# A decoder layer on one core: who makes the bias of the softmax exponential, VectorE or ScalarE

## The chip, the core and the metric

The kernel runs on one core of a Trainium2 chip. The core has five engines with a program each: TensorE (PE in the profile, its weight loads PEld), VectorE (DVE), ScalarE (ACT), GpSimd (POOL) and SyncE (SP), which issues the DMAs. The engines meet through semaphores: an instruction can wait for a semaphore to reach a value and can raise one when it is done. The metric is the device time of one execution in microseconds (us). The median of three runs of the kernel before is 2336.15 us (2335.95 to 2338.48).

## The reference

One pre-norm decoder layer over 4 sequences of 1024 tokens with 1024 features, in three parts, each with a residual: causal self-attention, a product with a context matrix in emulated 8-bit floats, and an expert-choice mixture of 16 experts. The change lies in the first part alone:

```python
q = (einsum('bld,ed->ble', x, wq) + bq)          # 16 heads of 64
k = (einsum('bld,ed->ble', x, wk) + bk)          # 2 heads, tiled to 16
v = (einsum('bld,ed->ble', x, wv) + bv)
attn = einsum('bhqd,bhkd->bhqk', q, k) * HEAD_DIM ** -0.5
attn = where(tril, attn, -inf)
attn = softmax(attn, axis=-1)
out = einsum('bhqk,bhkd->bhqd', attn, v)
x = x + einsum('ble,de->bld', out, wo)           # x was normalised before wq, wk, wv
x = x + xattn(layernorm(x), ctx, mask)
x = x + ffn(layernorm(x), router_w, router_b, expert_w, expert_b)
```

## The kernel before

Every product of the attention is done with fp32 values split into two fp16 parts, so a product is three matmuls. The attention goes tile by tile: a tile is 128 query rows of one sequence, 8 tiles to a sequence, 32 in all. Tile `i` of a sequence sees `(i + 1) * 128` keys. In the four narrow tiles (`i < NARROW`) a unit of work is a pair of heads, in the four wide tiles it is one head, which makes 96 units a sequence and 384 in all. `unit_of(g)` gives the tile and the place in it of unit `g`, `heads_at(g)` how many heads are done with it.

For each unit four things are done. `unit_scores` (PE, L740 to L743) writes the scores into PSUM. `row_max` (DVE, L1416 and L1418) takes the negated row maximum `negmax`, and makes of it the bias of the exponential, `ebias = negmax * CEXP + ln(1024)`. `exponentials` (ACT, L1050) writes `prob = exp(CEXP * score + ebias)` and sums it along the row (a second instruction, ACTIVATION_READ_ACCUMULATOR). Then `prob` is transposed: PE writes it block by block to PSUM (L771 in narrow tiles, L775 in wide ones), ACT copies the high fp16 part out (`prob_high`, L1059 and L1064) and DVE takes the low part (`prob_low`, L1427 and L1433). PE multiplies that with the values (L783 to L785), and ACT takes the result out and divides it by the row sum (`evacuate_o`, L1072).

The order on each engine is written out by hand, two units deep. For unit `g` PE waits until `prob` of `g` is there, does the scores of `g + 2`, the transpositions of `g` (they wait for `prob_low` of `g - 1`, which frees their PSUM), a share of the projections of the next and last tiles (`fill`), and the values of `g - 1` (they wait for `evacuate_o` of the pair of heads before). DVE does `row_max(g + 2)` and then `prob_low(g)`; ACT does `exponentials(g + 1)` and then `prob_high(g)`, in wide tiles with `evacuate_o` between. Between these stand the instructions of other work: splits of q and k, statistics of the norms, scaling of the context.

Semaphores around the change: DVE raises `max_ready` with `negmax` and itself waits for it before it makes `ebias`; it raises `ebias_ready`, for which ACT waits at the head of `exponentials`. `scores_done` releases `row_max`.

Of the kernel before, what the change touches and what calls it, by code (L numbers as in the profile page):

```python
# [27 lines left out]
P = 128  # L28
F32 = mybir.dt.float32
# [3 lines left out]
ALU = mybir.AluOpType  # L33
ACT = mybir.ActivationFunctionType
# [15 lines left out]
LN_P = 6.931471805599453  # L50
# [7 lines left out]
NARROW = 4  # L58
# [11 lines left out]
def decoder_layer(nc, x, ctx_w, mask, wq, bq, wk, bk, wv, bv, wo, router_w, router_b, expert_w, expert_b, out):  # L70
# [9 lines left out]
    with ExitStack() as ctx:  # L80
# [3 lines left out]
        def small(name, shape, dt):  # L84

            t = nc.alloc_sbuf_tensor_at(name, shape, dt, offset=top[0])
            n = mybir.dt.size(dt)
            for s in shape[1:]:
                n *= s
            top[0] += -(-n // 32) * 32  # L90
            return t
# [4 lines left out]
        id_big = small("id_big", [P, P], F16)  # L96
        future = small("future", [P, P], F16)
        eps = small("eps", [P, 1], F32)
        bqk = small("bqk", [P, PAIRS + 1], F32)
        bv_b = small("bv_b", [P, P], F32)  # L100
        rw = small("rw", [P, DT, 2 * E], F16)
# [30 lines left out]
        negmax = small("negmax", [P, 2, 2], F32)  # L132
        ebias = small("ebias", [P, 2, 2], F32)
# [89 lines left out]
        S_W, S_A, S_WO, S_R, ALPHA, CEXP, U_O, U_R, S_X, S_C, U_XC, S_E, U_E, BND = range(14)  # L223
        col = lambda c: sc[:, c:c + 1]

        def sem(name):
            return ctx.enter_context(nc.semaphore(name))
# [53 lines left out]
        max_ready = sem("max_ready")  # L281
        ebias_ready = sem("ebias_ready")
# [111 lines left out]
        for t in range(NT):  # L394
            for kind, arg, pairs in tile_groups(t):
                half = 1 if t % QT < NARROW else 0
                b = t // QT + 1 - half
                if kind == "q":
                    n = qk_n["q", b, half, arg] = len(qk_n)
                elif kind == "k":  # L400
                    n = qk_n["k", b, half] = len(qk_n)
                elif kind == "v":
                    n = v_n[b, half] = len(v_n)
                else:
                    n = 2 * (t - 1) + arg
# [14 lines left out]
        def unit_of(g):  # L420

            b, u = divmod(g, UNITS)
            if u < NARROW * PAIRS:
                return b * QT + u // PAIRS, u % PAIRS
            u -= NARROW * PAIRS
            return b * QT + NARROW + u // HEADS, u % HEADS

        def heads_at(g):

            t, u = unit_of(g)  # L430
            return t * HEADS + (2 * u + 2 if t % QT < NARROW else u + 1)
# [14 lines left out]
        def flat(ap):  # L446
            return ap.rearrange("p a f -> p (a f)")
# [538 lines left out]
        def _(act):  # L986
            A = nc.scalar.activation
# [48 lines left out]
            def exponentials(g):  # L1036

                t, u = unit_of(g)
                i = t % QT
                slot = g % 2  # L1040
                width = (i + 1) * P
                act.wait_ge(ebias_ready, heads_at(g))
                for j in range(2 if i < NARROW else 1):
                    if i < NARROW:
                        src = ps[:, S_BANK + 2 * slot + j, 0:width]
                        h = 2 * u + j
                    else:
                        src = flat(ps[:, S_BANK + 2 * slot:S_BANK + 2 * slot + 2, :])[:, 0:width]
                        h = u
                    A(prob[:, slot, 512 * j:512 * j + width], src, ACT.Exp, scale=col(CEXP), bias=ebias[:, slot, j:j + 1],  # L1050
                      accum_out=rsum[:, h:h + 1]).then_inc(prob_ready, 1)
# [56 lines left out]
            def attention(t):  # L1108
# [14 lines left out]
                for p in range(PAIRS):  # L1123
                    pair = t * PAIRS + p
                    if i < NARROW:
                        if pair >= 2 and (i or p):
                            evacuate_o(pair - 2)
                        if t and p == 1:
                            o_high(t - 1, 1)
                        if p == 5:  # L1130
                            o_high(t, 0)
                        exponentials(g0 + p + 1)
                        prob_high(g0 + p)
                    else:
                        g = g0 + 2 * p
                        if i == NARROW and p == 0:
                            evacuate_o(pair - 2)
                        exponentials(g + 1)
                        prob_high(g)
                        if p < PAIRS - 1 or i < QT - 1:  # L1140
                            exponentials(g + 2)
                        evacuate_o(pair - 1)
                        if p == 0 and i:
                            o_high(t - 1, 1)
                        if p == 4:
                            o_high(t, 0)
                        prob_high(g + 1)
                        if p == PAIRS - 1 and i == QT - 1 and b < B - 1:
                            exponentials(g + 2)
                    extras(p)  # L1150
# [76 lines left out]
        @block.vector  # L1227
        def _(dve):
            V = nc.vector
            V.memset(eps[:], EPS).then_inc(eps_set, 1)  # L1230
            V.memset(am3[:], 0.0).then_inc(mag_used, 2)
            dve.sem_inc(cq_stored, 16)


            V.memset(amx[:], 0.0).then_inc(scal_step, 1)


            bst8 = vt[:].rearrange("p a q -> p (a q)")[:, 0:QT * 12].rearrange("p (t c s) -> p t c s", t=QT, s=6)
            for n in range(QT):
                if n % 2 == 0:  # L1240
                    dve.wait_ge(x0_loaded[n // 2], 16)
                for c in range(2):
                    last = V.bn_stats(bst8[:, n, c, :], x_b0[:, n, c * 512:c * 512 + 512])
            last.then_inc(x0_step, 1)
            dve.wait_ge(x0_step, 1)
            for n in range(QT):
                last = V.bn_aggr(mv8[:, n, :], bst8[:, n, :, :])
            last.then_inc(x0_mv, 1)
            dve.wait_ge(eps_set, 1)
            dve.wait_ge(x0_sd, 1)  # L1250
            V.reciprocal(rs8[:], rs8[:]).then_inc(x0_rs, 1)
            dve.wait_ge(x0_rs, 1)
# [153 lines left out]
            def row_max(g):  # L1406

                t, u = unit_of(g)
                i = t % QT
                slot = g % 2  # L1410
                heads = 2 if i < NARROW else 1
                n = heads_at(g)
                dve.wait_ge(scores_done, n)
                src = ps[:, S_BANK + 2 * slot:S_BANK + 2 * slot + 2, :]
                src = src[:, :, 0:(i + 1) * P] if i < NARROW else flat(src)[:, 0:(i + 1) * P]
                V.tensor_reduce(negmax[:, slot, 0:heads], src, AX_X, ALU.max, negate=True).then_inc(max_ready, heads)  # L1416
                dve.wait_ge(max_ready, n)
                V.tensor_scalar(ebias[:, slot, 0:heads], negmax[:, slot, 0:heads], col(CEXP), LN_P, ALU.mult, ALU.add)\  # L1418
                    .then_inc(ebias_ready, heads)

            def prob_low(g):

# [83 lines left out]
            def attention(t):  # L1506
# [59 lines left out]
                for p in range(PAIRS):  # L1566
                    pair = t * PAIRS + p
                    if pair:
                        row_sums(pair - 1)
                    for g in [g0 + p] if i < NARROW else [g0 + 2 * p, g0 + 2 * p + 1]:  # L1570
                        if g + 2 <= LAST and not batch_end(g):
                            row_max(g + 2)
                        prob_low(g)
                        if g == g0 + (p if i < NARROW else 2 * p):
                            ended(pair - 1)
                        if batch_end(g) and g % 2:
                            row_max(g + 1)
                            row_max(g + 2)
                    extras(p)
# [314 lines left out]
```

## Time and profile before

| | |
|---|---|
| median of three runs | 2336.15 us |
| the profiled execution, its own time | 2337.13 us |
| its span, first to last instruction | 2335.3 us |
| PE busy | 2098.9 us, 90% |
| DVE busy | 1843.9 us, 79% |
| ACT busy | 1322.3 us, 57% |
| POOL busy | 425.4 us, 18% |
| granted TensorE clock, mean | 0.961 |

The span is cut into the preparation up to about 145 us, the attention from there to about 1785 us, the end of the attention and its scales to about 1850 us, and then the second and third parts of the layer. The exponentials stand between 149 and 1779 us.

A share of the span is a mean over stages with different limits, so the stages are read one by one: by windows, by who waited for whom, and by the instructions in order of time.

### The profile page before, as it was taken

The numbers are of one execution on the slowest core, as the hardware profiler recorded it, in microseconds if no ns is written. First come the engines' busy times: TensorE is split into PE (matmuls) and PEld (weight loads), VectorE is DVE, ScalarE is ACT, GpSimd is POOL, SyncE is SP. The second block draws the span as 40 slices with busy tenths as digits, with TensorE's granted clock in tenths as the row PEclk, the third lists the DMA queues.
The fourth block names the chain that finished last, engine by engine and source line by source line (L and its number), as shares of the span: only waits on it lengthen the run. The fifth ranks groups of instructions, "written<-read, shape, count | busy, mean of one in ns | idle before, by whom it ended". The sixth has DMA issues, their size and how long they took to land.

```text
span 2335.3 us, 45689 instructions
## 1 busy us (share of the span) xinstructions
PE 2098.9 (90%) x18372; PEld 1287.4 (55%) x18402; DVE 1843.9 (79%) x3571; ACT 1322.3 (57%) x2866; POOL 425.4 (18%) x313
## 2 busy tenths in 40 slices
PE   4778889998899999979999997898997799999997
PEld 3435556665466666636666663555664355555543
DVE  7765788886688888668888864677997999995469
ACT  4345667776467777646777754557884344442111
POOL 0000002210231221113112112242111000002049
PEclk9879999999899999989999998899999899999999
DMA  7353332222233222223322211224324456541077
GB/s 272 92 152 80 97 96 60 60 60 57 62 99 79 60 60 60 55 64 78 100 60 60 60 47 55 60 73 137 89 62 140 119 184 198 150 118 55 1 270 271
DMA packets 212804, 230.66 MB, mean 99 GB/s; under 512 B 162032, under 2 KB 162160, under 8 KB 212592
## 3 DMA queue, kind: packets, MB, share of 16 engines
q1 hardware_dynamic: 212592, 227.73, 33.7%
q8 instruction: 145, 2.38, 0.4%
q14 instruction: 67, 0.55, 0.1%
HBM read 130.17 MB, written 59.77 MB: 81 GB/s over the span
## 4 chain that ended last, share of the span: by engine, by line
PE 41%; DVE 29%; ACT 10%; issue 6%; DMA 6%; POOL 2%; SPq 1%; DVEq 0%; ACTq 0%; POOLq 0%
DVE pT L1433 5%; DVE negmax L1416 4%; PE ps L775 4%; PE ps L711 3%; PE ps L712 3%; PE ps L713 3%; ACT prob L1050 3%; PE ps L940 2%; PE ps L941 2%; PE ps L942 2%; DVE q_sb L1384 2%; PE ps L808 2%; PE ps L740 2%; PE ps L743 2%; PE ps L809 2%
## 5 line engine op out<-in xcount | busy, mean ns | idle before, releaser
L1050 ACT ACTIVATE prob<-ps,ebias,sc 128x512 f32<-128x512 f32 (+7 forms) x512 | 424.3, 834 | 121.8 <-DVE ebias L1418 120.2
L1416 DVE TENSOR_REDUCE negmax<-ps 128x1 f32<-128x768 f32 (+7 forms) x384 | 362.7, 945 | 86.6 <-PE ps L743 85.7
L1433 DVE TENSOR_TENSOR pT<-ps,pT 128x384 f16<-128x384 f32 (+2 forms) x640 | 350.4, 589 | 77.8 <-ACT pT L1064 76.7
L1064 ACT ACTIVATE pT<-ps 128x384 f16<-128x384 f32 (+2 forms) x640 | 300.3, 524 | 82.5 <-PE ps L775 79.2
L740 PE MATMUL ps<-k_sb,q_sb 128*128 128x512 f16 (+3 forms) x768 | 253.0, 331 | 26.9 <-ACT prob L1050 17.1
L783 PE MATMUL ps<-v_sb,pT 128*128 128x64 f16 x2304 | 243.4, 193 | 13.0 <-ACT o_sb L1072 12.1
L775 PE MATMUL ps<-id_f,prob 128*128 128x128 f32 x1664 | 236.1, 278 | 20.6 <-DVE pT L1433 18.6
L743 PE MATMUL ps<-k_sb,q_sb 128*128 128x512 f16 (+3 forms) x768 | 249.1, 330 | 0.0
L808 PE MATMUL ps<-woT,oT 128*128 128x512 f16 x512 | 202.2, 395 | 48.8 <-DMA oT<-o_hl 42.9
L784 PE MATMUL ps<-v_sb,pT 128*128 128x64 f16 x2304 | 243.4, 193 | 0.0
L785 PE MATMUL ps<-v_sb,pT 128*128 128x64 f16 x2304 | 243.4, 193 | 0.0
L783 PEld LDWEIGHTS ps<-v_sb,pT 128*128 128x128 f16 x2304 | 210.1, 98 | 59.7 <-ACT o_sb L1072 16.5
L1072 ACT ACTIVATE o_sb<-ps,rinv 128x64 f32<-128x64 f32 x512 | 132.2, 312 | 190.1 <-PE ps L785 172.3
L711 PE MATMUL ps<-xT,wT 128*128 128x512 f16 x576 | 223.2, 387 | 8.8 <-DVE woT L1312 5.6
L784 PEld LDWEIGHTS ps<-v_sb,pT 128*128 128x128 f16 x2304 | 206.3, 98 | 41.9 <-issue 1.1
L712 PE MATMUL ps<-xT,wT 128*128 128x512 f16 x576 | 222.7, 387 | 0.0
L713 PE MATMUL ps<-xT,wT 128*128 128x512 f16 x576 | 221.8, 385 | 0.0
L775 PEld LDWEIGHTS ps<-id_f,prob 128*128 128x128 f32 x1664 | 184.7, 141 | 52.8 <-DVE pT L1433 39.1
L785 PEld LDWEIGHTS ps<-v_sb,pT 128*128 128x128 f16 x2304 | 206.4, 98 | 0.0
L809 PE MATMUL ps<-woT,oT 128*128 128x512 f16 x512 | 201.8, 394 | 0.0
L810 PE MATMUL ps<-woT,oT 128*128 128x512 f16 x512 | 201.2, 393 | 0.0
L1822 POOL TENSOR_SCALAR root<-root 128x1 f32<-128x1 f32 x24 | 12.8, 532 | 1017.1 <-DVE root L1356 1017.1
(234 smaller groups left out, 4436.2 us busy)
## 6 DMA issues: line engine op xcount, KB each, us to landing
cx<-in_ctx_dram SPq DMA_DIRECT2D x64, 512.0 KB, 4.2
x<-in_x_dram SPq DMA_DIRECT2D x32, 512.0 KB, 3.6
x_dram<-x SPq DMA_DIRECT2D x32, 512.0 KB, 3.3
x1l<-x_dram SPq DMA_DIRECT2D x32, 512.0 KB, 3.3
x_dram<-x1l SPq DMA_DIRECT2D x29, 512.0 KB, 2.6
x2l<-x_dram SPq DMA_DIRECT2D x28, 512.0 KB, 5.2
out_dram<-x2l SPq DMA_DIRECT2D x28, 512.0 KB, 4.0
xa<-in_x_dram SPq DMA_DIRECT2D x24, 512.0 KB, 4.3
```

Of the source, the lines that this page charges most:

```text
L711: mm(bank, wT[:, 0, d, cols], xT[:, 0, d, toks], start=(d == 0), stop=False)
L712: mm(bank, wT[:, 0, d, cols], xT[:, 1, d, toks], start=False, stop=False)
L740: mm(bank, q, k_sb[:, j, 0, c:c + n], start=True, stop=False)
L743: last = mm(bank, q, k_sb[:, j, 1, c:c + n], start=False, stop=True)
L775: last = nc.tensor.transpose(psT[:, blocks.start + n, :], prob[:, g % 2, k * P:(k + 1) * P], id_f[:])
L783: mm(o, own(0, t), v_sb[:, t, 0, vc], start=(t == 0), stop=False)
L784: mm(o, own(0, t), v_sb[:, t, 1, vc], start=False, stop=False)
L785: last = mm(o, own(1, t), v_sb[:, t, 0, vc], start=False, stop=(t == i))
L1050: A(prob[:, slot, 512 * j:512 * j + width], src, ACT.Exp, scale=col(CEXP), bias=ebias[:, slot, j:j + 1], accum_out=rsum[:, h:h + 1]).then_ ...
L1064: A(pT[:, slot, 0, keys, :], psT[:, blocks, :], ACT.Copy).then_inc(pT_hi, 1)
L1416: V.tensor_reduce(negmax[:, slot, 0:heads], src, AX_X, ALU.max, negate=True).then_inc(max_ready, heads)
L1433: V.tensor_tensor(pT[:, slot, 1, keys, :], psT[:, blocks, :], pT[:, slot, 0, keys, :], ALU.subtract)\
```

## The change

`ebias` is made by ACT with an activation of the Identity function, one column a head, with the scale `CEXP` and a bias `lnp` that holds ln(1024), both a pointer to one value a partition. It waits for `max_ready`, and the exponential behind it, on the same engine, waits for `ebias_ready`, which that activation raises. DVE's instruction and its wait for its own `max_ready` are gone; one `memset` of `lnp` is added at the very start of DVE's program, and the tile `lnp` moves what lies behind it in SBUF by 32 bytes.

```diff
+        lnp = small("lnp", [P, 1], F32)
...
                 width = (i + 1) * P
+                heads = 2 if i < NARROW else 1
+                act.wait_ge(max_ready, heads_at(g))
+                A(ebias[:, slot, 0:heads], negmax[:, slot, 0:heads], ACT.Identity, scale=col(CEXP), bias=lnp[:])\
+                    .then_inc(ebias_ready, heads)
                 act.wait_ge(ebias_ready, heads_at(g))
-                for j in range(2 if i < NARROW else 1):
+                for j in range(heads):
...
+            V.memset(lnp[:], LN_P)
             V.memset(eps[:], EPS).then_inc(eps_set, 1)
...
                 V.tensor_reduce(negmax[:, slot, 0:heads], src, AX_X, ALU.max, negate=True).then_inc(max_ready, heads)
-                dve.wait_ge(max_ready, n)
-                V.tensor_scalar(ebias[:, slot, 0:heads], negmax[:, slot, 0:heads], col(CEXP), LN_P, ALU.mult, ALU.add)\
-                    .then_inc(ebias_ready, heads)
```

On DVE, a stretch of the seventh tile of the second sequence (896 keys) stands so before; `negmax` is the maximum, `pT` the low half of the transposed `prob`:

```order
L1416 TENSOR_REDUCE negmax<-ps 128x1
L1418 TENSOR_SCALAR ebias<-negmax,sc 128x1
L1433 TENSOR_TENSOR pT<-ps,pT 128x512
L1433 TENSOR_TENSOR pT<-ps,pT 128x384
L1384 TENSOR_TENSOR q_sb<-qt,q_sb 64x512 x2
L1416 TENSOR_REDUCE negmax<-ps 128x1
L1418 TENSOR_SCALAR ebias<-negmax,sc 128x1
L1433 TENSOR_TENSOR pT<-ps,pT 128x512
L1433 TENSOR_TENSOR pT<-ps,pT 128x384
```

and so after the change:

```order
L1422 TENSOR_REDUCE negmax<-ps 128x1
L1436 TENSOR_TENSOR pT<-ps,pT 128x512
L1436 TENSOR_TENSOR pT<-ps,pT 128x384
L1390 TENSOR_TENSOR q_sb<-qt,q_sb 64x512 x2
L1422 TENSOR_REDUCE negmax<-ps 128x1
L1436 TENSOR_TENSOR pT<-ps,pT 128x512
L1436 TENSOR_TENSOR pT<-ps,pT 128x384
```

The two rows of L1418 are gone, and `prob_low` stands right behind the maximum.

On ACT, the same stretch of the program before (L1021 and L1027 take a projected q out of PSUM):

```order
L1021 ACTIVATE qt<-ps,bqk,sc 128x512
L1027 ACTIVATE q_sb<-qt 64x512 x2
L1050 ACTIVATE prob,rsum<-ps,ebias,sc 128x896
L1064 ACTIVATE pT<-ps 128x512
L1064 ACTIVATE pT<-ps 128x384
L1050 ACTIVATE prob,rsum<-ps,ebias,sc 128x896
L1072 ACTIVATE o_sb<-ps,rinv 128x64 x2
L1083 ACTIVATE o_hl<-o_sb 128x512
```

and after the change:

```order
L1022 ACTIVATE qt<-ps,bqk,sc 128x512
L1028 ACTIVATE q_sb<-qt 64x512 x2
L1045 ACTIVATE ebias<-negmax,lnp,sc 128x1
L1055 ACTIVATE prob,rsum<-ps,ebias,sc 128x896
L1069 ACTIVATE pT<-ps 128x512
L1069 ACTIVATE pT<-ps 128x384
L1045 ACTIVATE ebias<-negmax,lnp,sc 128x1
L1055 ACTIVATE prob,rsum<-ps,ebias,sc 128x896
L1077 ACTIVATE o_sb<-ps,rinv 128x64 x2
L1088 ACTIVATE o_hl<-o_sb 128x512
```

An instruction of one column (L1045) has come in ahead of each unit's exponentials, and so ahead of everything that ACT does behind them.

## Rows read from the trace of the kernel before

**Rows 1.** The page: busy time, share of the span, instructions.
```profile
span 2335.3 us, 45689 instructions
...
PE 2098.9 (90%) x18372; PEld 1287.4 (55%) x18402; DVE 1843.9 (79%) x3571; ACT 1322.3 (57%) x2866; POOL 425.4 (18%) x313
```
**Rows 2.** Waits, whole span: who waited for whom, us, times, longest.
```profile
ACT prob L1050 <- DVE ebias L1418: 120.2, 112, 4.2
...
DVE pT L1433 <- ACT pT L1064: 76.7, 58, 6.6
DVE pT L1427 <- ACT pT L1059: 58.7, 21, 8.0
...
PEld ps L775 <- DVE pT L1433: 39.1, 111, 2.2
...
PEld ps L771 <- DVE pT L1433: 25.9, 26, 7.6
...
PEld ps L771 <- DVE pT L1427: 18.3, 21, 4.7
...
PE ps L740 <- ACT prob L1050: 17.1, 20, 3.5
...
PE ps L783 <- ACT o_sb L1072: 12.1, 11, 3.3
```
**Rows 3.** Windows of two wide tiles: stretch, length, busy us (count) by engine.
```profile
core 0: us, PE busy (x) PEld busy (x) DVE busy (x) ACT busy (x) POOL busy (x), PEclk, DMA share, GB/s
846.60:904.70 58.10, 57.30 (x624) 38.59 (x622) 51.39 (x103) 43.90 (x91) 10.75 (x10) 1.00 0.25 60
...
1638.50:1683.40 44.90, 43.41 (x513) 30.43 (x511) 42.81 (x93) 37.41 (x86) 9.30 (x3) 1.00 0.34 79
```
**Rows 4.** Timeline of DVE: start us, us, instruction, [idle before, releaser].
```profile
161.58 0.42 DVE L1427 TENSOR_TENSOR pT<-ps,pT 128x256 f16<-128x256 f32 x1 [2.30 <-ACT pT L1059]
...
165.31 0.40 DVE L1416 TENSOR_REDUCE negmax<-ps 128x2 f32<-128x256 f32 x1
165.82 0.23 DVE L1418 TENSOR_SCALAR ebias<-negmax,sc 128x2 f32<-128x2 f32 x1
165.96 0.42 DVE L1427 TENSOR_TENSOR pT<-ps,pT 128x256 f16<-128x256 f32 x1
...
1778.12 1.28 DVE L1433 TENSOR_TENSOR pT<-ps,pT 128x512 f16<-128x512 f32 x2
...
1780.25 1.29 DVE L1433 TENSOR_TENSOR pT<-ps,pT 128x512 f16<-128x512 f32 x2
```
**Rows 5.** Groups by line and shape, DVE's bias: busy us, mean ns, idle before.
```profile
L1418 DVE TENSOR_SCALAR ebias<-negmax,sc 128x1 f32<-128x1 f32 x256 | 54.8, 214 | 9.1
L1418 DVE TENSOR_SCALAR ebias<-negmax,sc 128x2 f32<-128x2 f32 x128 | 42.9, 335 | 14.1 <-DVE negmax L1416 0.5
```
**Rows 6.** Timeline, POOL and DVE about 602 us.
```profile
601.96 2.35 POOL L1842 TENSOR_TENSOR cq<-cx 128x1024 bf16<-128x1024 f32 x1
...
602.53 1.80 DVE L1418 TENSOR_SCALAR ebias<-negmax,sc 128x2 f32<-128x2 f32 x1
```
**Rows 7.** Groups by line and shape, activations of ACT near in kind, and a table load.
```profile
L1185 ACT ACTIVATE x<-x1l,nb,rs 128x1024 f32<-128x1024 f32 x32 | 39.7, 1239 | 9.9 <-DVE nb L1688 9.9
...
L1089 ACT ACTIVATE xhl<-xa 128x1024 f16<-128x1024 f32 x24 | 25.5, 1062 | 1.2 <-DVE xa L1361 1.2
...
L1179 ACT ACTIVATE sd<-mv,eps 128x1 f32<-128x1 f32 x32 | 9.4, 295 | 118.7 <-DVE mv L1678 118.7
...
L1050 ACT ACT_TABLE_LOAD x1 | 1.3, 1283 | 0.0
```
**Rows 8.** Timeline of ACT in a wide tile of 896 keys.
```profile
845.47 0.78 ACT L1021 ACTIVATE qt<-ps,bqk,sc 128x512 f32<-128x512 f32 x1 [0.75 <-PE ps L713]
846.28 1.27 ACT L1027 ACTIVATE q_sb<-qt 64x512 f16<-64x512 f32 x2
...
848.66 0.96 ACT L1064 ACTIVATE pT<-ps 128x512 f16<-128x512 f32 x2
849.51 1.11 ACT L1050 ACTIVATE prob<-ps,ebias,sc 128x896 f32<-128x896 f32 x1
```

## The prediction

> **What bounds the kernel now.** I read the page first, then the waits, then windows of single tiles, then the timelines of DVE and ACT. By the page PE is busy for 90% of a span of 2335.3 us, DVE for 79%, ACT for 57% [rows 1]. The windows say where that share is a limit. In a wide tile of the second sequence PE is busy for 57.30 of 58.10 us, so hardly anything can be won there, while DVE is at 51.39 and ACT at 43.90. In a wide tile of the last sequence, where PE has fewer projections to fill with, PE is at 43.41 of 44.90 us, DVE at 42.81 and ACT at 37.41 [rows 3]. So PE sets the pace nearly everywhere in the attention, and DVE stands close behind it. What the change can move is the time in which PE waits.
>
> The waits name three places. PE's weight loads wait ahead of the transpositions for `prob_low`: 111 + 26 + 21 = 158 times, 39.1 + 25.9 + 18.3 = 83.3 us. PE waits ahead of the scores for an exponential 20 times (17.1 us), and ahead of the values for `evacuate_o` 11 times (12.1 us) [rows 2]. Of the first kind one has to ask who was late behind DVE. DVE itself waited for ACT's high half only 58 + 21 = 79 times [rows 2], so either engine can be the late one. Following the timeline unit by unit I count 126 units whose first transposition is held by over 0.03 us. In 38 of them `prob_low` came late because of ACT (the first starts at 161.58 us, the last at 1780.25 us); in 88 DVE went from the maximum through `ebias` into `prob_low` without a pause (the first at 165.96 us, the last at 1778.12 us) [rows 4]. The two kinds are priced with opposite signs.
>
> **What goes from DVE.** 384 instructions, 54.8 + 42.9 = 97.7 us of DVE's time [rows 5]. On the path it is not the duration that counts but the stretch from the end of the maximum to the start of `prob_low`: 165.31 + 0.40 = 165.71 us to 165.96 us, 0.25 us [rows 4]. With `ebias` gone `prob_low` can follow at once, so each of the 88 units gains up to 0.25 us, in all at most 22.0 us. Some of these waits of PE are themselves shorter than that and give back only their own length; I take 0.20 us each, 17.6 us. If the transposed high half were always late as well, the gain would be nothing; that is the other end.
>
> There is a second gain. The instructions of two columns take 335 ns in the mean, those of one column 214 ns [rows 5]; the difference, 128 x 0.121 = 15.5 us, comes from a few long ones, such as the one that took 1.80 us and ended with a POOL instruction beside it (602.53 + 1.80 = 604.33 us against 601.96 + 2.35 = 604.31 us) [rows 6]. If they lie on the path as often as the others (88 of 384), this is 15.5 x 88 / 384 = 3.5 us, between 0 and 15.5.
>
> The row shows a VectorE instruction on SBUF that ends when GpSimd's does [rows 6]. The Trainium skill, page "SBUF — State Buffer", section "Who interferes with whom", says that a tensor_scalar can take the port pair that VectorE shares with GpSimd, that the later one is blocked for the whole instruction, and that ScalarE waits for nobody. Had it read PSUM, as the maximum does, the rule would make the second gain zero; by this rule it stays, and a bias made on ACT can't be caught that way.
>
> **What comes to ACT.** 384 activations of one or two columns with two pointer operands. No row shows one. The nearest is the square root of one column with one pointer, 295 ns; two pointers cost 1239 - 1062 = 177 ns over none at 1024 columns, so one more is 89 ns, and I take 295 + 89 = 384 ns. The bounds are 295 ns (the row as it is) and 295 + 177 = 472 ns [rows 7].
>
> By the Trainium skill, page "ScalarE: Activation LUTs", section "What ACT_TABLE_LOAD costs", an activation without pointers takes 186 ns and 0.833 ns a column, and each pointer about 93 ns more: an estimate of 373 ns here, with which the sum below would be 0.8 us lower. The same page, section "Rules for kernel authors", advises VectorE for an add and a multiply, and so speaks against this change; of that the rows show the two durations, 214 ns there and 295 ns or more here.
>
> The exponential must also wait for this activation on its own engine. Where ACT waits for itself, the next instruction starts 846.28 - (845.47 + 0.78) = 0.03 us after the end, where without a wait it starts ahead of it, 849.51 against 848.66 + 0.96 = 849.62 us [rows 8]. Identity takes over that early start, so an exponential behind a busy ACT comes 0.38 + 0.03 = 0.41 us later, and so does all that stands behind it: `prob_high`, for which DVE waits, and `evacuate_o`. The range is 0.32 to 0.50 us.
>
> Where ACT had nothing to do and waited for `ebias` (112 times [rows 2]) the exponential came about 0.28 us after the maximum (0.25 us and the hand-over); now it comes after one hand-over of 0.03 us, Identity and another 0.03 us, 0.44 us. That is 0.16 us worse. In only one of the 38 units does the exponential stand behind such a wait, so I put these at nothing. The cover is PE's fill; if it were gone in a quarter of them, 28 x 0.16 = 4.5 us.
>
> **The sum**, against the profiled execution's own 2337.13 us, which is 0.98 us above the median of the runs:
> - 88 units where DVE was late: -17.6 us (0 to -22.0)
> - long `ebias` beside POOL: -3.5 us (0 to -15.5)
> - 38 units where ACT was late: 38 x 0.41 = +15.6 us (12.2 to 19.0)
> - 20 waits for an exponential: 20 x 0.41 = +8.2 us (0 if these only shift a later wait, to 10.0)
> - 11 waits for `evacuate_o`: 11 x 0.41 = +4.5 us (0 to 5.5)
>
> This gives +7.2 us: 2344.3 us as profiled, 2343.4 us as a median, 0.3% slower. The `memset` falls into the wait for the first loads and costs nothing; were it not hidden it would be one small instruction, under 0.3 us. The 32 bytes by which SBUF moves have no row; I put them at nothing.
>
> **The rivals.**
>
> *VectorE's relief wins.* DVE is the engine next to PE in both windows, and it has 88 late units against ACT's 38. If ACT's 0.41 us disappears in its idle time (7.5 us in the tight tile, 14.2 us in the other [rows 3]) while the gains stay, the time falls by up to 22.0 + 3.5 = 25.5 us; with half of ACT's toll of 28.3 us still paid, by 21.1 - 14.2 = 6.9 us, to 2329 us. For it speaks the count; against it that ACT's bursts, not its mean, hold PE (849.51 us in rows 8 comes right behind other work).
>
> *ScalarE becomes the bound.* In the tight wide tile 16 units add 16 x 0.41 = 6.6 us to ACT's 37.41 us, which is 44.0 us in a tile of 44.90 us [rows 3], while DVE falls to about 39. If ACT is the last one from there on, DVE's gains are void in all such units and the toll is paid in full: +28.3 us, 2364 us. It decides from the point where ACT's time and its waits for PE's transpositions no longer fit into PE's stretch between two units. For it speaks that the work moved is dearer there than here; against it that in three sequences of four ACT would come to 43.90 + 6.6 = 50.5 of 58.10 us and keeps room.
>
> *Nothing moves.* PE is at 57.30 of 58.10 us, and both effects fall into its shadow: 2336 us, within 2 us.
>
> *The change does more than it says.* If Identity weren't in the table that Exp uses, two loads a unit would be needed, 768 x 1.283 us [rows 7] = 985 us on ACT. But ACT's program holds four loads before and four after, so I give it no chance.
>
> **How the numbers follow.** I give my forecast 0.45, with a range of its own of 2337 to 2352 us; ScalarE as the bound 0.22; VectorE's relief 0.20; nothing moves 0.13. A measurement of this kernel can tell about 0.2%, 4.7 us, from no change. Slower by more (over 2340.8 us): the second case whole and two thirds of the forecast, 0.22 + 0.31 = 0.53. Faster by more: most of the third case, 0.18. Same: the rest, 0.29. The range from 2326 to 2360 us leaves the far ends of the second and third cases outside.
>
> **What would show it.** In the profile of the changed kernel the group of the new activation shows its duration, 0.38 us in the mean, 147 us busy in all, and the exponential behind it starts 0.03 us after it. DVE loses some 98 us of busy time, and its maximum is followed by `prob_low` at once. DVE's waits for ACT's high half become more than 79, and PE's waits for an exponential more than 20. ACT's wait ahead of the bias is counted at the new line, and is shorter than 120.2 us. If PE's waits for `prob_low` fall below 70 us while those for the exponential stay near 17, the second price was too high, and the first rival holds. If ACT is busy for over 95% of the tight wide tile, the second rival holds. An activation of 0.30 us or less would make the forecast wrong by its price, 69 x 0.08 = 5.5 us.

## The result, and the profile after

The changed kernel takes 2353.99 us (median of four runs, 2352.73 to 2355.5) against 2336.05 us for the kernel before in the same comparison: a ratio of 1.0077, 95% interval 1.0059 to 1.0094. It is slower by 0.8%, 18 us, where 7 us were forecast. The direction and the wide range hold; the forecast's own range ended at 2352 us and is missed by 2 us. The scores are now L741 to L744, the transpositions L772 and L776, the values L784 to L786, the exponential L1055, `prob_high` L1064 and L1069, `evacuate_o` L1077, the maximum L1422 and `prob_low` L1430 and L1436.

The page, busy time of each engine, and two groups by line (busy us, mean ns, idle before, releaser):

```profile
span 2353.6 us, 45690 instructions
...
PE 2106.7 (90%) x18372; PEld 1291.1 (55%) x18402; DVE 1764.4 (75%) x3188; ACT 1452.8 (62%) x3250; POOL 425.9 (18%) x313
...
L1055 ACT ACTIVATE prob<-ps,ebias,sc 128x512 f32<-128x512 f32 (+7 forms) x512 | 423.1, 828 | 12.8
...
L1045 ACT ACTIVATE ebias<-negmax,lnp,sc 128x1 f32<-128x1 f32 (+1 forms) x384 | 149.5, 389 | 90.7 <-DVE negmax L1422 89.4
```

Against [rows 1] DVE has lost 79.5 us of busy time, less than the 97.7 us of its bias, as a bias runs partly beside the start of the next instruction (to 165.82 + 0.23 = 166.05 us, where that starts at 165.96 [rows 4]); ACT has gained 130.5. The Identity takes 389 ns in the mean, where 384 was forecast, so its price is no part of the miss.

The waits of the changed kernel (who waited for whom, us, times, longest):

```profile
DVE pT L1436 <- ACT pT L1069: 161.9, 136, 7.4
...
DVE pT L1430 <- ACT pT L1064: 90.5, 37, 8.7
ACT ebias L1045 <- DVE negmax L1422: 89.4, 90, 5.2
...
PEld ps L776 <- DVE pT L1436: 33.4, 93, 1.5
PE ps L741 <- ACT prob L1055: 33.1, 34, 5.5
...
PEld ps L772 <- DVE pT L1436: 22.2, 32, 6.8
...
PE ps L784 <- ACT o_sb L1077: 16.7, 15, 3.5
...
PEld ps L772 <- DVE pT L1430: 14.8, 21, 4.3
```

Beside [rows 2] three things are to be seen. The waits of PE's weight loads for `prob_low` have become shorter: 33.4 + 22.2 + 14.8 = 70.4 us where they were 83.3. PE's waits for an exponential have nearly doubled, from 17.1 us in 20 places to 33.1 in 34. And DVE, relieved, waits for ACT 136 + 37 = 173 times (252.4 us) instead of 79 times (135.4 us): the engine that lost the work now stands and waits for the engine that got it.

To add this up I took each matmul of the attention from its first transposition on, from its start to the start of the next, above the pace that its kind and shape keep when nothing holds them (the 20th percentile), and sorted the excess by what came next. The attention (to the last product with the values) is 18.2 us longer, and the excesses change like this:

| PE is held ahead of | before to after, us | forecast, us |
|---|---|---|
| scores, by an exponential | +17.2 | +8.2 |
| values, by `evacuate_o` | +5.4 | +4.5 |
| transpositions, by `prob_low` | -10.0 | -17.6 - 3.5 + 15.6 = -5.5 |
| none of these three: within a stream of matmuls, and ahead of the projections | about +6 | none |

The last line lies mostly in streams of projections, as in the second tile of the third sequence. Windows of it, before and then after (length, busy us and count of each engine, granted clock as a share of its higher level, DMA share, GB/s):

```profile
1027.17:1073.44 46.27, 39.46 (x363) 25.42 (x364) 31.63 (x67) 24.14 (x67) 11.09 (x10) 0.93 0.26 74
```

```profile
1034.86:1083.05 48.19, 40.83 (x363) 25.89 (x364) 29.90 (x59) 27.39 (x76) 11.08 (x10) 0.89 0.27 71
```

PE is busy 1.4 us longer for the same 363 matmuls, at a granted clock of 0.89 instead of 0.93. In both kernels PE stands 5.9 us for a DMA in this tile, ahead of the output projection, and meanwhile the clock falls from the higher of its two levels (2.4 GHz) to the lower (1.2 GHz). These are the stretches at the lower one, before and then after:

```profile
1041.69:1048.51 6.82, 3.21 (x8) 1.20 (x9) 2.48 (x6) 0.00 (x0) 0.00 (x0) 0.50 0.19 38
```

```profile
1049.25:1059.48 10.23, 5.77 (x25) 2.48 (x26) 3.46 (x8) 0.50 (x2) 0.00 (x0) 0.50 0.13 26
```

In the two traces a matmul of the output projection starts 0.216 us behind the last at the higher level and 0.427 us at the lower. Over the table's stretch the clock stood at the lower level for 116 us before and 134 us after, and PE was busy in 79 and 93 of them. At half the clock these 14 us more of work cost some 7 us (an estimate), about what the last line holds. Whether the change brings the lower clock is not shown: in one trace each, the kernels below that add nothing on ScalarE have 79 to 87 us of such work, and those that add an instruction in every unit 85 to 99.

### The profile page after: what moved, and what is told of

Read it like the earlier page. It is cut to its first block, busy times and chain, and to the rows that moved or that the text cites. A ratio compares the mean times of both kernels' runs of the same rounds, so it can differ in the third digit from the quotient of the medians.

```text
span 2353.6 us, 45690 instructions
## 1 busy us (share of the span) xinstructions
PE 2106.7 (90%) x18372; PEld 1291.1 (55%) x18402; DVE 1764.4 (75%) x3188; ACT 1452.8 (62%) x3250; POOL 425.9 (18%) x313
## 4 chain that ended last, share of the span: by engine, by line
PE 40%; DVE 26%; ACT 14%; issue 8%; DMA 5%; POOL 2%; SPq 1%; DVEq 0%; ACTq 0%; POOLq 0%
DVE pT L1436 5%; DVE negmax L1422 4%; PE ps L776 3%; ACT prob L1055 3%; PE ps L712 3%; PE ps L713 3%; PE ps L714 3%; PE ps L941 2%; PE ps L809 2%; PE ps L942 2%; PE ps L943 2%; DVE q_sb L1390 2%; ACT pT L1069 2%; PE ps L810 2%; PE ps L811 2%
## 5 line engine op out<-in xcount | busy, mean ns | idle before, releaser
L1436 DVE TENSOR_TENSOR pT<-ps,pT 128x384 f16<-128x384 f32 (+2 forms) x640 | 351.4, 591 | 163.3 <-ACT pT L1069 161.9
L1055 ACT ACTIVATE prob<-ps,ebias,sc 128x512 f32<-128x512 f32 (+7 forms) x512 | 423.1, 828 | 12.8
L1422 DVE TENSOR_REDUCE negmax<-ps 128x1 f32<-128x768 f32 (+7 forms) x384 | 362.7, 946 | 87.3 <-PE ps L744 86.2
L1069 ACT ACTIVATE pT<-ps 128x384 f16<-128x384 f32 (+2 forms) x640 | 297.8, 521 | 32.4 <-PE ps L776 31.7
L741 PE MATMUL ps<-k_sb,q_sb 128*128 128x512 f16 (+3 forms) x768 | 252.9, 331 | 43.2 <-ACT prob L1055 33.1
L784 PE MATMUL ps<-v_sb,pT 128*128 128x64 f16 x2304 | 244.2, 194 | 17.6 <-ACT o_sb L1077 16.7
L776 PE MATMUL ps<-id_f,prob 128*128 128x128 f32 x1664 | 235.0, 278 | 19.8 <-DVE pT L1436 18.7
L744 PE MATMUL ps<-k_sb,q_sb 128*128 128x512 f16 (+3 forms) x768 | 249.3, 330 | 0.0
L784 PEld LDWEIGHTS ps<-v_sb,pT 128*128 128x128 f16 x2304 | 210.4, 98 | 66.2 <-ACT o_sb L1077 23.3
L786 PE MATMUL ps<-v_sb,pT 128*128 128x64 f16 x2304 | 244.0, 194 | 0.0
L1077 ACT ACTIVATE o_sb<-ps,rinv 128x64 f32<-128x64 f32 x512 | 131.5, 310 | 165.2 <-PE ps L786 149.8
L776 PEld LDWEIGHTS ps<-id_f,prob 128*128 128x128 f32 x1664 | 185.9, 141 | 49.0 <-DVE pT L1436 33.4
L786 PEld LDWEIGHTS ps<-v_sb,pT 128*128 128x128 f16 x2304 | 206.8, 98 | 0.0
L1045 ACT ACTIVATE ebias<-negmax,lnp,sc 128x1 f32<-128x1 f32 (+1 forms) x384 | 149.5, 389 | 90.7 <-DVE negmax L1422 89.4
```

Of the source, the lines that this page charges most:

```text
L741: mm(bank, q, k_sb[:, j, 0, c:c + n], start=True, stop=False)
L776: last = nc.tensor.transpose(psT[:, blocks.start + n, :], prob[:, g % 2, k * P:(k + 1) * P], id_f[:])
L784: mm(o, own(0, t), v_sb[:, t, 0, vc], start=(t == 0), stop=False)
L786: last = mm(o, own(1, t), v_sb[:, t, 0, vc], start=False, stop=(t == i))
L1069: A(pT[:, slot, 0, keys, :], psT[:, blocks, :], ACT.Copy).then_inc(pT_hi, 1)
L1436: V.tensor_tensor(pT[:, slot, 1, keys, :], psT[:, blocks, :], pT[:, slot, 0, keys, :], ALU.subtract)\
```

## The experiments

The theory (A) was that ScalarE's toll costs more than VectorE's relief gives. The rivals: the shift of SBUF by the new tile costs it (L); VectorE's relief is void, as the high halves are late anyway (V); the wait on ScalarE's own semaphore costs it, not the instruction (W). Ratios are to the kernel before in the same comparison; gains and losses in us are taken from the medians.

**The layout alone.** The kernel before, with the new tile and its `memset`.

```diff
+        lnp = small("lnp", [P, 1], F32)
...
+            V.memset(lnp[:], LN_P)
```

> The kernel before with only the tile lnp and its memset added, so that everything behind it in SBUF lies 32 bytes further; the bias is still made by VectorE. ScalarE's toll (theory A: the 0.42 us that each activation and its wait put into ScalarE's queue make the whole loss) expects no change, 2336 us within 3. The rival that the layout costs the time (theory L) expects 2350 us or more.

2338.25 us, ratio 0.9998 (0.9987 to 1.0008). The layout costs nothing, and L falls.

**The relief alone.** VectorE's bias is gone and nothing takes its place: the exponential's bias is the constant `lnp`, here ln(1024) - 24, so the row maximum is left out.

```diff
-                act.wait_ge(ebias_ready, heads_at(g))
+                act.wait_ge(max_ready, heads_at(g))
...
-                    A(prob[...], src, ACT.Exp, scale=col(CEXP), bias=ebias[:, slot, j:j + 1],
+                    A(prob[...], src, ACT.Exp, scale=col(CEXP), bias=lnp[:],
...
-                dve.wait_ge(max_ready, n)
-                V.tensor_scalar(ebias[...], negmax[...], col(CEXP), LN_P, ALU.mult, ALU.add).then_inc(ebias_ready, heads)
```

> VectorE's side of the change alone: VectorE makes no bias, ScalarE waits for the maximum and takes a constant as the bias (it leaves out the per-row bias, and so scales each row's exponentials differently from the reference before the division by their sum). Theory A expects what the prediction priced as VectorE's relief, -21 us or somewhat less: 2318 us (2312 to 2326). If the relief is void because TensorE is busy anyway (theory V), 2336 us; then ScalarE's toll is only what the change lost, 18 us.

2310.73 us, ratio 0.9884 (0.9866 to 0.9902): -27 us, more than expected. Its waits:

```profile
DVE pT L1432 <- ACT pT L1065: 103.2, 86, 7.2
...
DVE pT L1426 <- ACT pT L1060: 76.5, 36, 8.3
...
PEld ps L776 <- DVE pT L1432: 23.3, 69, 1.9
...
PE ps L741 <- ACT prob L1051: 17.3, 20, 3.5
```

The waits for an exponential stand as they did [rows 2], and the transpositions gain: by the same sum as above, -23.7 us. V falls.

**The toll alone.** VectorE keeps its bias, and ScalarE runs the same Identity, with the same waits, into a tile that nobody reads.

```diff
+                act.wait_ge(max_ready, heads_at(g))
+                A(idle[:, slot, 0:heads], negmax[:, slot, 0:heads], ACT.Identity, scale=col(CEXP), bias=lnp[:])\
+                    .then_inc(idle_ready, heads)
+                act.wait_ge(idle_ready, heads_at(g))
                 act.wait_ge(ebias_ready, heads_at(g))
...
```

> ScalarE's side of the change alone: VectorE makes the bias as before, and ScalarE also makes one into a tile that nobody reads, with the same waits as in the changed kernel ahead of and behind it. Theory A: the toll is what the change lost and what the relief gave back together, 18 + 18 = 36 us: 2372 us (2362 to 2380). Theory V: 2354 us, as much as the change itself. The prediction's own price, 28 us, gives 2364 us.

2370.62 us, ratio 1.0139 (1.0124 to 1.0155): +32.5 us. Its waits (L743 scores, L774 and L778 transpositions, L786 values):

```profile
PEld ps L778 <- DVE pT L1442: 45.2, 126, 1.8
...
PE ps L743 <- ACT prob L1058: 32.1, 35, 5.7
...
PE ps L786 <- ACT o_sb L1080: 14.1, 15, 3.3
```

The 34 waits for an exponential of the changed kernel are here too (35, 32.1 us): they are the toll's. Relief and toll together would be -27.4 + 32.5 = +5.1 us, close to the forecast's +7.2 (by luck: relief and toll are 6 and 4 us larger than the forecast's -21.1 and +28.3, and cancel), but the kernel with both is at +18. Some 13 us are lost between them: beside the toll the relief is worth only 32.5 - 18 = 14.5 us. The waits show where. DVE's waits for ACT's high halves are 135.4 us before, 103.2 + 76.5 = 179.7 us with the relief, 107.3 + 71.1 = 178.4 us with the toll, and 252.4 us with both, 30 us more than the two add up to: much of what DVE gains, it waits for ACT.

**A shorter instruction in its place.** The changed kernel, with a Copy whose scale is a constant; ln(1024) is left out.

```diff
-                A(ebias[...], negmax[...], ACT.Identity, scale=col(CEXP), bias=lnp[:])
+                A(ebias[...], negmax[...], ACT.Copy, scale=2.0 ** -9)
```

> The changed kernel with the bias made by a Copy with a constant scale, so an activation without pointers, 0.2 us instead of 0.387 us (it leaves out ln(1024), a factor that the division by the sum takes out). Theory A: the toll of a unit falls from 0.42 to 0.23 us, so of some 36 us of toll 16 go: 2338 us (2332 to 2346). The rival that the extra wait between two engines' semaphores costs the time, and not the time in ScalarE's queue (theory W), expects nearly all of it to stay: 2350 us or more.

2332.22 us, ratio 0.9972 (0.9961 to 0.9983): 6.5 us faster than before, where the longer instruction was 18 us slower. The waits and semaphores are the same, so W falls as the main cause; the duration counts:

```profile
L1045 ACT ACTIVATE ebias<-negmax 128x1 f32<-128x1 f32 (+1 forms) x384 | 79.0, 206 | 91.7 <-DVE negmax L1422 90.3
```

**One operand.** The same, with the scale read from `col(CEXP)`.

> The changed kernel with its Identity made a Copy with one per-row operand, the scale; ln 1024 is left out. Theory A (each unit pays the instruction's duration on ScalarE, and VectorE's relief is the same in all of these kernels): about 0.295 us an instruction, halfway between the constant-scale Copy (0.203 us, -6.5 us) and the Identity with two operands (0.387 us, +18 us), so 2344 us on this scale of 2338, ratio 1.0025 (1.000 to 1.005). Rival S (a step: below some duration it hides wholly): within 3 us of one of the two ends.

2342.99 us, ratio 1.0015 (1.0005 to 1.0025), near neither end, so there is no step (S falls).

```profile
L1045 ACT ACTIVATE ebias<-negmax,sc 128x1 f32<-128x1 f32 (+1 forms) x384 | 114.2, 297 | 92.8 <-DVE negmax L1422 91.3
```

**The short one beside VectorE's bias.** The toll run with the constant-scale Copy as the unread instruction.

> The toll run again (the kernel before, VectorE's bias kept, an unread instruction ahead of the exponentials with the same waits), but as the constant-scale Copy of about 0.203 us instead of the two-operand Identity of 0.387 us. Theory D (ScalarE's price goes by the instruction's duration, with no free part): with VectorE's bias gone the three durations 0.203, 0.295 and 0.387 us already lie 21.5, 32 and 43 us above the run without any bias on ScalarE, 0.28 us per us of added work; with VectorE's bias kept the long one cost +32.5, so this one costs 32.5 x 0.203 / 0.387 = +17 us, 2356 (2352 to 2360). Rival S (slack hides a short instruction where VectorE is not relieved): under +8 us. Rival H (the hand-over by semaphore, the same in both, is the price): over +26 us.

2356.99 us, ratio 1.0085 (1.0072 to 1.0098): +20 us, within theory D's range, so S and H fall. The five runs make a scale of doses; the loss is the difference of the ratios, in us of 2338:

| added on ScalarE | VectorE's bias gone: loss against the relief alone | VectorE's bias kept: loss against before |
|---|---|---|
| 206 ns x 384 = 79 us | (0.9972 - 0.9884) x 2338 = 21 us | 0.0085 x 2338 = 20 us |
| 297 ns x 384 = 114 us | 31 us | |
| 389 ns x 384 = 149 us | 45 us | 32.5 us |

About a quarter of what is added ahead of the exponentials reaches the end, 0.22 to 0.30 of it, and down to 0.2 us a unit no part is free: ScalarE is busy for 59% of the span in this run, and 0.2 us a unit already cost 20 us. A line through each column gives -6 and +6 us for an instruction of no length, so no price of the waits by themselves is seen, though no run has them alone. In the sum above, PE's time ahead of the scores grows with the dose: +10.0, +13.4 and +17.2 us with VectorE's bias gone, and +8.1 and +15.6 us with it kept.

**The toll behind the exponentials.** The same Identity, unread, from a constant tile, behind each unit's exponentials instead of ahead of them. It doesn't wait for the maximum, and the exponentials don't wait for it; its one wait, for the Identity of the unit before, never holds it (idle before it: 0.0 us).

```diff
                       accum_out=rsum[:, h:h + 1]).then_inc(prob_ready, 1)
+                if g:
+                    act.wait_ge(idle_ready, heads_at(g - 1))
+                A(idle[:, slot, 0:heads], quiet[:, 0:heads], ACT.Identity, scale=col(CEXP), bias=lnp[:])\
+                    .then_inc(idle_ready, heads)
```

> The kernel before, VectorE's bias kept, with the unread two-operand Identity of the toll run (there +32.5 us, ahead of the exponentials) issued behind each unit's exponentials instead, from a constant tile and with no wait. ScalarE does the same work. Theory A (most of the toll is the exponential starting later, half of it the waits for exponentials, +15.6): the exponential of a unit whose scores ScalarE waited for is not delayed, the high half behind it is, so about half, +15 us, 2353 (2348 to 2360), with TensorE's waits for exponentials near the 17 us of the kernel before and those for the transposes' buffers above 83. Rival Q (ScalarE's queue is simply longer, wherever the instruction stands): +28 to +35, 2366 to 2373.

2364.11 us, ratio 1.0105 (1.0085 to 1.0124): +25 us, between the two theories, so neither had the size. Its waits (L744 scores, L775 and L779 transpositions):

```profile
PEld ps L779 <- DVE pT L1444: 51.7, 127, 2.2
...
PEld ps L775 <- DVE pT L1444: 29.5, 38, 7.6
...
PEld ps L775 <- DVE pT L1438: 21.6, 22, 4.8
...
PE ps L744 <- ACT prob L1055: 19.4, 23, 4.3
```

Where it pays is as theory A had it: the waits for an exponential are almost as before (in the sum +2.3 us, where the toll ahead gave +15.6), and the weight loads' waits for `prob_low` are 51.7 + 29.5 + 21.6 = 102.8 us instead of 83.3 (+16.8 in the sum, where the toll ahead gave +8.1). ScalarE's order decides which of PE's waits grows, and most of the price is paid either way.

**VectorE's bias behind the evictions.** Nothing goes to ScalarE; VectorE makes `ebias` behind `prob_low` instead of ahead of it.

```diff
                             row_max(g + 2)
                         prob_low(g)
+                        if g + 2 <= LAST and not batch_end(g):
+                            bias(g + 2)
...
```

> The kernel before, with VectorE's bias instruction moved behind the two low-half evictions that follow it; nothing goes to ScalarE. VectorE loses the pause between row maximum and bias and evicts some 0.25 us earlier, and every exponential that ScalarE stands idle for starts later by the two evictions (about 1.1 us) and by what they wait for. Theory A (the start of the exponential is what TensorE pays for, and 112 units have ScalarE waiting for the bias): slower, +25 us, 2364 (2350 to 2390), ScalarE's wait ahead of the exponential well above the 120 us of before. Rival V (VectorE's lateness with the low halves decides): -5 to -15 us, 2324 to 2334.

2390.25 us, ratio 1.0223 (1.0208 to 1.0238): +53 us, twice what was expected. The waits:

```profile
ACT prob L1050 <- DVE ebias L1423: 292.1, 227, 4.6
DVE pT L1438 <- ACT pT L1064: 205.2, 179, 7.0
...
PEld ps L783 <- ACT o_sb L1072: 58.7, 105, 4.0
...
PE ps L740 <- ACT prob L1050: 20.7, 27, 4.5
```

ScalarE stands for 292.1 us where it stood for 120.2 [rows 2], and everything behind its exponentials comes late, DVE's low halves too (179 waits). The pause between maximum and `prob_low` can't be had by a later bias. Theory A named the cause, but put the price on PE's waits for the exponentials, which hardly grow (27, 20.7 us; +5.3 us in the sum). Those of its weight loads for `evacuate_o` do, from 13 and 16.5 us before to 105 and 58.7. In the sum the price is spread: +15.6 us ahead of the values, +13.4 ahead of the transpositions and +17.6 ahead of the projections.

**The bias where it hurts least.** ScalarE makes it only in units in which, before, VectorE was late and ScalarE stood waiting: three of eight in the third and fourth tile of sequences 2 and 3, six of sixteen in wide tiles (one in the eighth tile of the first three sequences), five in the wide tiles of the last sequence, 89 of 384 in all. VectorE makes the others.

> The changed kernel with ScalarE making the bias only in units that the trace of before showed VectorE late in and ScalarE waiting (in the narrow tiles of sequences 2 and 3 three units of eight, in the wide tiles six of sixteen, in the last sequence five, in each eighth tile one); VectorE makes it in the others. Theory A with the toll paid only where ScalarE is late: most of the relief is kept and little of the toll, 2328 us (2322 to 2336). Rival N: late units change with the order, so the selection does not hold, and the time is a share of the full change's, 2338 to 2346.

2330.10 us, ratio 0.9956 (0.9942 to 0.9971): 9 us faster than before, so N falls. Units can be told apart by a trace, but this is a third of what the relief alone is worth.

**No bias at all.** The power of two in `CEXP` is put into the scales with which q and k leave PSUM, so the scores are already scaled; the exponential takes the negated maximum as its bias, and no scale (ln(1024) is left out).

```diff
-                act.wait_ge(ebias_ready, heads_at(g))
+                act.wait_ge(max_ready, heads_at(g))
...
-                    A(prob[...], src, ACT.Exp, scale=col(CEXP), bias=ebias[:, slot, j:j + 1],
+                    A(prob[...], src, ACT.Exp, bias=negmax[:, slot, j:j + 1],
...
-                A(qt[:], ps[:, bank, :], ACT.Identity, scale=col(ALPHA), bias=bias).then_inc(qt_ready, 1)
+                A(qt[:], ps[:, bank, :], ACT.Identity, scale=col(ALPHA_Q if key[0] == "q" else ALPHA_K), bias=bias).then_inc(qt_ready, 1)
...
```

`ALPHA_Q` is `ALPHA * CEXP * 16` and `ALPHA_K` is `ALPHA / 16`; the biases of q and k are scaled alike; those lines, and the removal of VectorE's bias, are not shown.

> No bias is made at all: the power of two CEXP is put into the scales of q and k, so that the scores leave TensorE already scaled, and the exponential takes the negated row maximum itself as bias and no scale (ln 1024 is left out). Against the kernel before, VectorE loses the bias of every unit (that alone, with the constant kept out, was -27 us) and ScalarE's 512 exponentials lose one per-row operand. If an operand costs what separated the two Identity/Copy forms (0.387 against 0.203 us for two), each exponential is some 0.09 us shorter, and of 384 units perhaps 120 have ScalarE late: -11 us more, 2300 us (2292 to 2310). Rival P: the operand costs an exponential nothing, 2311, as with the bias removed alone. Rival T: TensorE is the bound by now and gives nothing more back, 2308 to 2312 with ScalarE's busy time lower.

2300.76 us, ratio 0.9834 (0.9815 to 0.9852): 38 us faster than the kernel before, and by the two ratios 2.4% faster than the changed one; it lies below what P and T allowed. The exponential of 1024 columns before, and here (busy us, mean ns, idle before, releaser):

```profile
L1050 ACT ACTIVATE prob<-ps,ebias,sc 128x1024 f32<-128x1024 f32 x64 | 77.2, 1206 | 17.4 <-DVE ebias L1418 16.6
```

```profile
L1050 ACT ACTIVATE prob<-ps,negmax 128x1024 f32<-128x1024 f32 x64 | 71.6, 1119 | 10.2 <-DVE negmax L1419 9.4
```

Each of the 512 exponentials is about 0.09 us shorter, 834 to 744 ns in the mean over all shapes, and ScalarE's 46 us less give some 11 us beyond the relief alone: again about a quarter.

## Why the prediction was right, and where it was wrong

**The price of the Identity** (0.384 us): right, 0.389. The exponential follows 0.03 us behind its end, as forecast: 807.83 + 0.39 = 808.22 us to 808.25, below.

**The relief of VectorE** (-17.6 and -3.5 us): its sign and place are right; alone it gives -27 us, 6 more than forecast and within the bounds of the two terms (0 to -37.5).

**Units where ACT was late** (+15.6 us): the sum of this term and the two of the relief, -5.5 us, came out at -10.0 at PE's transpositions. It is the step in which the two sides meet: alone they give -23.7 and +8.1 us there, -15.6, of which 5.6 us are lost when both are made. So the toll's price there (+15.6) was about twice too high, and the meeting of the two sides, which the sum left out, is what brings the result near the forecast: luck in part.

**Waits for `evacuate_o`** (+4.5 us): right, +5.4.

**Waits for an exponential** (20 x 0.41 = +8.2 us, bound 10.0): this is the step that failed. Unit by unit, 25 scores were held by more than 0.15 us before, 21 of them by an exponential and four by a split of q or k; they are now held by 11.0 us more in all. Of that 1.9 us belong to the third unit of the first sequence, ahead of the table's stretch, where PE now arrives 1.9 us earlier. The other 20 are held by 9.1 us more, 0.45 us each, so the price of one was about right. But 15 others, which had not waited, wait now, and take 7.5 us, 0.5 us each. I counted the units that waited and not those that had little to spare. One of them, the scores of the eighth unit of the sixth tile of the second sequence, is seen before the change in the timelines (start us, us, instruction, [idle before, releaser]) of ACT, PE and DVE:

```profile
802.21 0.99 ACT L1050 ACTIVATE prob<-ps,ebias,sc 128x768 f32<-128x768 f32 x1 [1.33 <-DVE ebias L1418]
...
806.20 1.27 ACT L1027 ACTIVATE q_sb<-qt 64x512 f16<-64x512 f32 x2
807.49 0.99 ACT L1050 ACTIVATE prob<-ps,ebias,sc 128x768 f32<-128x768 f32 x1
808.38 0.19 ACT L1050 ACTIVATION_READ_ACCUMULATOR prob<-ps,ebias,sc 128x1 f32 x1
...
808.63 0.39 PE L740 MATMUL ps<-k_sb,q_sb 128*128 128x512 f16 x1
...
800.99 0.94 DVE L1416 TENSOR_REDUCE negmax<-ps 128x1 f32<-128x768 f32 x1
```

and after the change:

```profile
807.83 0.39 ACT L1045 ACTIVATE ebias<-negmax,lnp,sc 128x1 f32<-128x1 f32 x1 [0.87 <-DVE negmax L1422]
808.25 0.99 ACT L1055 ACTIVATE prob<-ps,ebias,sc 128x768 f32<-128x768 f32 x1
...
812.23 1.27 ACT L1028 ACTIVATE q_sb<-qt 64x512 f16<-64x512 f32 x2
813.53 0.39 ACT L1045 ACTIVATE ebias<-negmax,lnp,sc 128x1 f32<-128x1 f32 x1
813.95 0.99 ACT L1055 ACTIVATE prob<-ps,ebias,sc 128x768 f32<-128x768 f32 x1
...
815.08 0.39 PE L741 MATMUL ps<-k_sb,q_sb 128*128 128x512 f16 x1 [0.69 <-ACT prob L1055]
...
806.85 0.94 DVE L1422 TENSOR_REDUCE negmax<-ps 128x1 f32<-128x768 f32 x1
```

Before, the exponential with its row sum ends at 808.38 + 0.19 = 808.57 us and the scores start at 808.63: no idle time is shown, and none is to spare. After, they stand for 0.69 us. Two delays make it up. From the end of the maximum to the first exponential it was 802.21 - 801.93 = 0.28 us and is 808.25 - 807.79 = 0.46: the 0.18 us of a unit in which ACT had stood waiting, which the prediction found (0.16) and put at nothing. From that exponential to the next, with ACT busy all the way, it was 5.28 us and is 5.70: 0.42, the forecast's 0.41. So a delay that PE doesn't see at its own unit is carried on by a busy stretch of ACT to a unit where PE does, and several delays can meet in one wait. That the delay of the exponentials causes these waits is what the toll behind them shows: the same work there leaves them almost as they were (+2.3 us in the sum).

**The rivals.** *VectorE's relief wins* would hold for a toll of 0.2 us (-6.5 us), not of 0.39. *ScalarE becomes the bound* named the right loss, but not to its full extent: the windows of the changed kernel's tiles that answer to [rows 3] are

```profile
852.69:911.21 58.52, 57.18 (x622) 38.78 (x621) 48.80 (x87) 49.37 (x107) 10.76 (x10) 1.00 0.24 60
1653.95:1700.22 46.27, 43.66 (x513) 30.22 (x511) 40.27 (x77) 42.35 (x102) 9.31 (x3) 1.00 0.28 78
```

with ACT busy for 42.35 of 46.27 us, 92% and not 95, and about half of the relief stays (14.5 of 27 us). *Nothing moves* falls with the 18 us. *The change does more than it says* falls too: the trace has four table loads before and four after.

**Operands and ports.** The activation of one or two columns took 389, 297 and 206 ns with two, one and no per-row operands, and an exponential of 1024 columns 87 ns less with one fewer. That is what the Trainium skill, page "ScalarE: Activation LUTs", section "What ACT_TABLE_LOAD costs", says of a pointer operand (about 93 ns each), and the trace agrees. The longest of the 384 Identities took 416 ns, where a bias on VectorE had taken 1.80 us [rows 6]; the rule of the Trainium skill, page "SBUF — State Buffer", section "Who interferes with whom", that ScalarE is not held up by the port that VectorE and GpSimd share, agrees with that.

Left open: whether the change brings the lower clock in streams of matmuls, and the whole of the 13 us between relief and toll. By the sum 5.6 us of them lie ahead of the transpositions, 1.6 ahead of the scores and 1.4 ahead of the values.

## What to carry to other kernels

Price a delay not by the waits that the profile shows, but by all units whose slack is smaller than the delay, and follow it through the busy stretch behind it: a unit without a shown wait can have nothing to spare. When work moves from one late engine to another, the gain and the loss don't add up, because the relieved engine then waits for the other; make each side alone to see it. Before an instruction is moved between engines, look for a way to need none of it: scales that are put into an earlier step, and constants instead of per-row operands, gave more here than either place.

## What the runs showed of the hardware

With a constant scale, and ln(1024) left out, an activation of one or two columns took 206 ns on ScalarE, about as long as the bias of one column on VectorE (214 ns [rows 5]); it is the two per-row operands, 183 ns together, that made ScalarE the dearer place. The exponential's own time also goes by its operands, at either width alike: without its scale operand it fell from 1206 to 1119 ns at 1024 columns and from 569 to 480 at 256.
